# Gradient matmuls in one block, a later value projection, quantisation moved within VectorE's program, and identity turnings in TensorE's waits, in an eight-core memory-attention and FP4 feed-forward kernel

**Trace summary.** One profiled execution on the slowest core, in us unless ns is written; L12 is line 12 of the kernel. 1 busy time (PEld: TensorE's weight loads), 2 busy tenths in 40 slices (PEclk: granted clock), 3 DMA queues, 4 the chain that ended last, 5 costly groups with the idle time before them and its releaser, 6 DMA issues.

```text
span 308.4 us, 5361 instructions; the slowest of 8 cores (302.3 to 308.4 us)
## 1 busy us (share of the span) xinstructions
PE 283.7 (92%) x2009; PEld 241.3 (78%) x2009; DVE 229.3 (74%) x518; ACT 128.9 (42%) x322; POOL 106.7 (35%) x135
## 2 busy tenths in 40 slices
PE   7689999999999999779999999999999998997973
PEld 6477978899988999668887988878888876764652
DVE  2444998797659465796959789787937789999962
ACT  3643644854474333334252524245252332533320
POOL 3550475255225200142525535362514444110112
PEclk9966999999999999999999999999999998897979
DMA  5899020000000000000000000000000000000001
GB/s 149 221 319 279 28 70 0 3 0 0 2 0 2 0 3 1 2 0 0 2 0 2 1 2 0 2 0 2 1 2 0 2 1 2 0 1 2 16 1 51
DMA packets 8249, 9.03 MB, mean 29 GB/s; under 512 B 1888, under 2 KB 6688, under 8 KB 8224
## 3 DMA queue, kind: packets, MB, share of 16 engines
q1 hardware_dynamic: 8224, 8.69, 9.7%
HBM read 8.17 MB, written 0.52 MB: 28 GB/s over the span
## 4 chain that ended last, share of the span: by engine, by line
PE 38%; DVE 16%; issue 3%; ACT 1%; POOLq 0%; POOL 0%; DVEq 0%; ACTq 0%
PE bank L1230 8%; PE bank L1360 4%; PE bank L1326 4%; PE bank L1314 4%; PE bank L1257 4%; PE bank L1348 3%; PE bank L1549 3%; PE bank L1269 2%; PE bank L1334 2%; PE bank L1263 2%; PE bank L1306 2%; DVE U L1009 1%; DVE h_max L932 1%; DVE yT L1117 1%; DVE yT L942 1%
## 5 line engine op out<-in xcount | busy, mean ns | idle before, releaser
L434 POOL TENSOR_TENSOR W<-U,w 128x512 f32<-128x512 f32 x32 | 41.3, 1290 | 37.1 <-DVE U L1009 37.1
L1230 PE MATMUL bank<-wkv_high,cur_high 128*128 128x512 f32 x64 | 28.9, 452 | 2.2 <-DVE wkv_low L788 1.0
L1009 DVE SCALAR_TENSOR_TENSOR U<-U,gates,mom 128x256 f32<-128x256 f32 x64 | 30.9, 522 | 0.0
L996 DVE SCALAR_TENSOR_TENSOR mom<-mom,gates,bank 128x256 f32<-128x256 f32 x64 | 27.6, 472 | 2.7 <-PE bank L1360 2.6
L1230 PE MATMUL bank<-wkv_high,cur_low 128*128 128x512 f32 x64 | 26.0, 407 | 0.0
L1230 PE MATMUL bank<-wkv_low,cur_high 128*128 128x512 f32 x64 | 26.0, 406 | 0.0
L414 POOL TENSOR_TENSOR vrs<-vss,neghalf 128x4 f32<-128x4 f32 x8 | 9.2, 1144 | 44.5 <-DVE vss L891 44.5
L1029 DVE SCALAR_TENSOR_TENSOR dh<-dsl,bank 128x512 f32<-128x512 f32 x12 | 8.2, 686 | 19.1 <-PE bank L1269 19.1
L1377 PE MATMUL bank<-wgu,raw_gate 128*128 128x320 f32 (+1 forms) x64 | 22.4, 496 | 0.0
L398 POOL CAST cur_high<-yT 128x256 fp32r<-128x256 f32 x11 | 6.0, 542 | 46.0 <-PE bank L1230 28.3
L872 DVE TENSOR_TENSOR dp<-bank,lrg 128x512 f32<-128x512 f32 x16 | 11.0, 688 | 12.0 <-PE bank L1263 11.8
(11 more groups left out here) (200 smaller groups left out, 721.2 us busy)
## 6 DMA issues: line engine op xcount, KB each, us to landing
W<-L_attn_w_kv SPq DMA_DIRECT2D x2, 512.0 KB, 8.3
mom<-L_attn_w_combine SPq DMA_DIRECT2D x1, 1024.0 KB, 15.4
wq<-L_attn_w_q SPq DMA_DIRECT2D x1, 1024.0 KB, 15.6
raw_down<-L_ffn_w_down SPq DMA_DIRECT2D x1, 704.0 KB, 13.4
raw_gate<-L_ffn_w_gate SPq DMA_DIRECT2D x1, 640.0 KB, 7.8
raw_up<-L_ffn_w_up SPq DMA_DIRECT2D x1, 640.0 KB, 7.3
W<-L_attn_w_kv SPq DMA_DIRECT2D x2, 256.0 KB, 3.6
wgu<-window SPq DMA_DIRECT2D x1, 512.0 KB, 6.2
```

Source lines behind the costliest of these rows:

```text
L434: nc.gpsimd.tensor_tensor(W_v[:, h:h + 2, c, :], u, w01[:, None, :].broadcast_to([P, 2, 2 * DH]), ALU.add).then_inc(pool_W, 1)
L996: nc.vector.scalar_tensor_tensor(out=mom_v[:, h, :], in0=mom_v[:, h, :], scalar=gates_v[:, h, chunk:chunk + 1], in1=dW_bank[pair][c][:, e ...
L1009: nc.vector.scalar_tensor_tensor(out=u_new, in0=u_old, scalar=gates_v[:, H + h, chunk:chunk + 1], in1=mom_v[:, h, :], op0=ALU.mult, op1=AL ...
L1230: ins = mm(dst[:, :], cur_v[load % 2][x][:, k, :], w[y][:, k, c0:c0 + GW], start=(k == 0 and j == 0), stop=(stop and k == KD - 1 and j == ...
```

**Starting point.**

| | us |
|---|---|
| median of 3 runs (305.32 to 307.41) | 307.21 |
| the profiled execution, its own time | 310.17 |
| its span on the slowest core (core 1) | 308.4 |
| spans of its eight cores | 302.3 to 308.4 |
| TensorE busy on core 1 | 283.7 (92%) |
| VectorE busy on core 1 | 229.3 (74%) |
| ScalarE, GpSimd busy on core 1 | 128.9, 106.7 |

**Task.**

```python
ss = rmsnorm(seq, store_g);  lr = sigmoid(ss @ w_step) * 0.01          # per token and head
mom_gate, decay = sigmoid(chunk_mean(ss) @ w_mom), sigmoid(chunk_mean(ss) @ w_decay)   # chunks of 64 tokens
keys, values = split(ss @ w_kv)
# per head and chunk, the gradient of the loss of a two-layer memory:
loss = sum(mean((silu(k @ W0) @ W1 - v) ** 2) * lr)
momentum = scan(mom_gate, -grad);  updates = scan(1 - decay, momentum)   # over the chunks
vals = silu(q @ (W0 + updates0)) @ (W1 + updates1)                      # q = shifted rmsnorm(seq) @ w_q
x = layernorm(seq + (rmsnorm(vals) * (gamma + 1) * gate) @ w_combine)
# feed-forward, fp4() = blocks of 16 scaled by their maximum and rounded to a grid of 8 magnitudes
h = silu(fp4(x) @ fp4(w_gate).T) * (fp4(x) @ fp4(w_up).T)
out = layernorm(x + fp4(h) @ fp4(w_down).T)
```

**Patch.** TensorE: in every own step but the last, the gradients of head 3 are no longer issued after `retrieve_vT` but together with head 2's, ahead of `queries`, so that all four heads' gradients are one block. The value projection of the next step, `values(n+1)`, goes from ahead of the gradients to behind `retrieve_vT`, ahead of `combine` (steps 9 to 14; in step 8 it stays). A helper `keep_clock` issues turnings of the identity into a region that nobody reads: 12 at the start instead of 10, 4 after the turned keys, 6 ahead of `keys(0)`, 8 after `h1(0)`, 6 ahead of `values(0)`, 12 ahead of `down(0, 0)`, and 5 in `down(j, 0)` for j = 2 and 3, which there are issued ahead of the wait for the turned hidden values.

VectorE: the first half of piece 6 is made at the end of step 6 and its second half in step 7 ahead of piece 7, which thus lies in step 7; the own tiles' rates and gates are made in step 3. So nothing but `updates_forward(1)` stands between step 7 and step 8. In steps 8, 9, 10 and 12 the whole piece is quantised ahead of `hidden_gradient`. In steps 11 and 13 the rest of a token tile goes behind `retrieve_norm`.

ScalarE: the squares of the pieces move with them, in the own steps ahead of `one_more` and `retrieve_x`. In the tail the evacuations of the turned hidden values of tile 2 are put between the squares of tile 3.

```diff
@@ scalar
+                if n == N0 - 1:
+                    square_weights(n - 1)
...
-                    square_weights(n - 1)
+                    square_weights(n - 1 if n < N0 - 1 else n)
...
                     momentum_forward(1)
-                    square_weights(N0 - 1)
...
+                if n in QUANTISED_AT:
+                    square_weights(QUANTISED_AT[n])
                 if n < LAST:
                     one_more(n + 1)
                 if r >= 1:
                     retrieve_x(r - 1)
-                if n in QUANTISED_AT:
-                    square_weights(QUANTISED_AT[n])
...
+            square_hidden(3, 0)
             for s in range(2):
-                square_hidden(3, s)
-            for j in range(2, OWN):
-                for s in range(2):
-                    h_transposed(j, s)
+                h_transposed(2, s)
+            square_hidden(3, 1)
+            for s in range(2):
+                h_transposed(3, s)
@@ vector
+                if n == N0 - 1:
+                    go(extra)
                 if n > 0:
-                    piece = quantise_weights(n - 1)
+                    piece = quantise_weights(n - 1 if n < N0 - 1 else n)
                     go(piece, 4)
...
+                if n == OWN_RATES_AT + 1:
+                    dve.wait_ge(lr_act, 2)
+                    step_scale(PRE, T)
...
+                if n == N0 - 2:
+                    extra = quantise_weights(n)
+                    go(extra, 4)
             updates_forward(1)
-            go(piece)
...
-                piece = quantise_weights(QUANTISED_AT[n]) if n in QUANTISED_AT else iter(())
-                go(piece, 4)
+                if n in QUANTISED_AT:
+                    go(quantise_weights(QUANTISED_AT[n]))
...
-                if n < LAST:
-                    go(tokens)
-                go(piece)
                 scan(n, hg, 0, (0,))
                 if r >= 1:
                     retrieve_norm(r - 1)
+                if n < LAST:
+                    go(tokens)
@@ tensor
+            def keep_clock(region, count):
+
+                for _ in range(count):
+                    tr(region, ident[:, :], ident[:, :])
+
+            unused = b_logits[:, 0:P]
+            keep_clock(unused, 12)
             for k in range(KD):
                 pe.wait_ge(k_in[k], 16)
                 turned_keys(0, k)
+            keep_clock(unused, 4)
...
             tokens_to_columns(*XGROUPS[0])
+            keep_clock(unused, 6)
             keys(0)
             h1(0)
+            keep_clock(unused, 8)
...
             tokens_to_columns(*XGROUPS[1])
+            keep_clock(unused, 6)
             values(0)
...
-                if 0 < r < RLAST:
-                    values(n + 1)
                 pe.wait_ge(dve_dh1, n + 1)
...
-                weight_grads(n, 1, (0,))
+                weight_grads(n, 1)
                 if n < LAST:
                     queries(n)
...
                 if r >= 1:
                     retrieve_vT(r - 1)
-                if n < LAST:
-                    weight_grads(n, 1, (1,))
-                else:
+                if 0 < r < RLAST:
+                    values(n + 1)
...
             def down(j, s):
-                pe.wait_ge(f_hT[s], j + 1)
                 if s == 0 and j >= 2:
                     pe.wait_ge(f_y, LN_OPS * (j - 2) + 1)
+                    keep_clock(b_down[j % 2][:, 2 * P:3 * P], 5)
+                pe.wait_ge(f_hT[s], j + 1)
...
+            keep_clock(b_down[0][:, 2 * P:3 * P], 12)
             down(0, 0)
```

More of the change, by code:

```diff
@@ L250, in titans_attention_then_fp4_ffn @@
         CONSTS = 9
-        WARM_UP = 10
         def tile_rows(t):
@@ L1066, in _ @@
                     combine_low(*COMBINED_AT[n])
-            piece = quantise_weights(N0 - 1)
-            go(piece, 4)
-            updates_forward(1)
-            go(piece)
-            dve.wait_ge(lr_act, 2)
-            step_scale(PRE, T)
-            nc.vector.tensor_scalar(lrg_v[:, PRE:T, 1, :], lrg_v[:, PRE:T, 1, :], 0.5, 0.5, ALU.mult, ALU.add).then_inc(lr_set, 1)
-            dve.wait_ge(gate_act, CPT + 1)
-            chunk_gates(CH, NCH)
+                if n == OWN_RATES_AT + 1:
+                    dve.wait_ge(lr_act, 2)
+                    step_scale(PRE, T)
+                    nc.vector.tensor_scalar(lrg_v[:, PRE:T, 1, :], lrg_v[:, PRE:T, 1, :], 0.5, 0.5, ALU.mult, ALU.add).then_inc(lr_set, 1)
+                    dve.wait_ge(gate_act, CPT + 1)
+                    chunk_gates(CH, NCH)
+                if n == N0 - 2:
+                    extra = quantise_weights(n)
+                    go(extra, 4)
+            updates_forward(1)
             dve.wait_ge(lr_set, 3)
@@ L1379, in hidden_half @@
                 ins.then_inc(f_gu[s], 1)
-            for _ in range(WARM_UP):
-                tr(b_logits[:, 0:P], ident[:, :], ident[:, :])
+            def keep_clock(region, count):
[3 more added lines that the diff above has]
+            keep_clock(unused, 12)
             for k in range(KD):
@@ L1509, in _ @@
                     pe.wait_ge(act_th, n + 2)
-                weight_grads(n, 1, (0,))
+                weight_grads(n, 1)
                 if n < LAST:
                     queries(n)
-                if n == LAST:
-                    weight_grads(n, 1, (1,))
+                else:
                     hidden_half(0, 1, 1)
@@ L1520, in _ @@
                     retrieve_vT(r - 1)
-                if n < LAST:
-                    weight_grads(n, 1, (1,))
-                else:
+                if 0 < r < RLAST:
+                    values(n + 1)
+                if n == LAST:
                     pe.wait_ge(dve_m, 8 * RLAST + 2)
```

**Predicted.** TensorE bounds the steps and VectorE the tail until about 294 us; the slowest core sets the time. Profiled 310.17 - 4.2 start - 2.3 steps 8 and 9 - 4.4 own steps - 2.5 tail = 296.8 us; range 291.5 to 302.5.

**Effect.** Faster: a run takes 3.0% less time than it did.

The changed kernel takes 297.32 us (median of 4 runs, 296.9 to 298.39) beside 307.27 us for the kernel before on the same chip (305.32 to 307.41): a ratio of 0.970, 95% interval 0.965 to 0.974. The profiled execution took 296.90 us.

What follows compares the result with a forecast made beforehand.

Steps and rivals of the forecast that it cites:

- Start: Before step 1: added turnings hold the clock, so core 1's low stretch goes, 4.5 us less 0.3 for fillers: -4.2 us.
- Rival B: Start and tail: the turnings don't hold the clock; start +1.7, tail only -1.0, time 304.2 us; chance 0.07.
- Steps 8 and 9: TensorE's holes of 1.24 and 1.85 us shrink and `h1(10)` comes earlier: -2.3 us, bounds -1.2 and -3.1.
- Own steps: Steps 9 to 14: one gradient block and late `values` remove a switch and waits: -4.4 us, bounds -6.3 and 0.
- rival A: Own steps and step 8: new waits take half of the own steps' gain; time 300.2 us; chance 0.20.
- (b): Own step 12: the norm must be there when queries end, 199.5; just in time, 0.1 us to spare or lack.
- Tail: ScalarE's earlier evacuation of tile 2 and turnings let `down(2)` start sooner at full clock: -2.5 us, bounds -3.2 and +1.1.
- Rival D: Own steps: `residual` waits for a later combine and VectorE becomes the bound; slower, 316 us; chance 0.03.

Runs made afterwards that it cites:

- e1: The changed kernel without its turnings of the identity, but for the 10 at the start that were there before: 298.58 us, ratio 0.970.
- e12: The changed kernel without its turnings but for the 10 at the start, timed again beside the changed kernel with more rounds: 299.71 us, ratio 0.969.
- e11: The changed kernel, unedited, timed again: 297.07 us, ratio 0.960.
- e2: The kernel before with all turnings of the change and nothing else: 307.03 us, ratio 0.996.
- e3: The changed kernel with VectorE's quantisation and token tiles, and ScalarE's square, in the own steps where they were before: 302.58 us, ratio 0.981.
- e7: The changed kernel with `values` ahead of the gradients again, the four heads' gradients still one block: 306.29 us, ratio 0.989.
- e8: The changed kernel with head 3's gradients behind `retrieve_vT` again and `values` still late behind them: 299.79 us, ratio 0.969.
- e9: The changed kernel with ScalarE's order in the tail as before, turnings kept: 301.59 us, ratio 0.971.
- e4: The changed kernel with the rest of a token tile in steps 11 and 13 behind `residual` instead of behind the norm: 296.33 us, ratio 0.960.
- e10: The changed kernel with a token tile's three late operations divided, one behind the norm and two behind `residual`: 297.21 us, ratio 0.960.

**Why the prediction held, and where it did not.**

**Time**: 296.8 forecast, 297.3 measured. The terms of the sum came out less evenly than that: the own steps brought 1.1 us less than forecast, and 0.7 more at the start and 0.4 more in the tail made that up, which is luck.

**Start, forecast -4.2 on core 1**: -4.9 there, by the mechanism named: idle waits, then a low clock. `values(0)` to the second a1 turning is 18.5 us, as said. Rival B falls with e1, e12 and e11. The Trainium skill ("TensorE: Matmul & The Clock Gate", section "Part 4: PE-mode transpose") says that the full rate does not engage for turnings. On core 1 twelve turnings and nothing else came first, and the next four took 0.66 us, where eight at the low clock had taken 1.97 before; the clock had risen with nothing but turnings run, so the measurement decides against that rule here. (The rise is read from these lengths; the profile's column of the granted clock stands at 1.00 from 1.5 us on.)

The 4.2 us are one core's loss in one execution. The prediction allowed for that: it noted that the median before was "3.0 lower than the profiled time, which had core 1's long low stretch", and let the sum stand for the runs since the cores would then lie together. They do, and the changed kernel's profiled execution is 0.4 us under its median; the medians show 10.0 of the 13.3 us that core 1's span lost. What failed is the use of the term after that: the expectations of e1 (302) and e2 (301.5 to 302.5) put it into medians in full, and 298.6 and 307.0 came. By e11 and e12 all the turnings, in the tail too, are worth 2.6 us in the median, and by e2 only 0.4% where other low stretches remain.

**Steps 8 and 9, forecast -2.3**: `h1(10)` came 16.1 us after step 8's start before (135.75 less 119.64) and 14.0 after (128.73 less 114.75), -2.1. The cost that was named, the uncovered evacuation of the queries, is there with 0.73. The wait for `dh` was to grow by 0.25 and grew by 0.32, from 0.40 to 0.72. A wait of 0.38 is left ahead of `h1(10)`.

**Own steps, forecast -4.4**: -3.3. Steps 10, 12 and 14 gave 1.1, 1.0 and 0.8 for 1.0, 1.0 and 0.7, step 9 1.0 for 0.7 (2.5 less the 1.5 of the hole's 2.1 that step 8 didn't show), and step 12's 7.37 us agree with the 7.42 of the sum. The step of the prediction that failed is steps 11 and 13, in sign: +0.3 each for -0.5. The working saw the rest of the token tile behind the norm and charged it to the sixth momentum operation; the next thing behind it in VectorE's order is `retrieve_low`, whose `vT_low` ends the combine, 0.96 us late. The rule to take from it: an operation moved behind X delays everything from there to its old place, and the first reader to starve is the one to find. That is also rival A in a small way: a new wait took 1.6 us of the own steps' gain.

**What each part brings** was told as a list of terms, but they don't add. Steps 9 to 14 together (the table's steps 8 to 14 less step 8, which piece 7's move shortens in every new order of VectorE), at the full clock:

```
                             VectorE's own steps as before   VectorE's own steps new
TensorE order as before      106.0                           107.9
block alone                  not run                         108.3
late values alone            not run                         104.3
block and late values        105.7                           101.1
```

VectorE's order alone loses 1.9 us, TensorE's alone gains 0.3, both gain 4.9. (The 106.0 is the kernel before, the only one of the six with piece 7 ahead of step 8; what its move does to step 9 is thus in all three differences, and no run tells it apart. The other five have it alike: from 105.7 or 107.9 to 101.1 it is 4.6 or 6.8.) One chain explains it: gradients of heads 0 and 1, first quarter of the scan, norm, turnings, ScalarE's copy, combine. TensorE comes to the norm 1.6 us sooner with `values` moved, so VectorE must drop its 1.56 us ahead of the scan (e3: 1.18 us of waiting for `ax`); and the time is worth something only if `values` stands between the turnings and the combine (e7: 0.83 us of waiting for vT). The prediction had the first as a condition, "(b) ... Just in time, with 0.1 to spare or to lack", but costed the block at the second switch alone; e8 shows that it brings 2.7, since it gives the norm its time too.

**Tail, forecast -2.5**: -2.9 (69.1 to 66.2). `down(2)` takes 2.95 us and starts 53.0 us behind the start of step 15 (281.92 less 228.9) for 55.4 (294.66 less 239.3); `down(3)` starts 2.8 us nearer to it, as the chain of the working had it within 0.3. The turnings "beside the evacuation" were not what kept the clock: e9 had the five and still took 4.45 to 5.70 us on five of eight cores. ScalarE's order took the wait away, 1.2 us, and with it the low stretch, 1.7 us. `down(2)` itself started 2.4 us nearer to step 15's start, where the working had 1.6. The twelve turnings ahead of `down(0, 0)`, costed at nothing, do bring something: up to 1.1 us on a core (e12).

**Rival D** did not come: `residual` was not late. But its condition was nearly met. VectorE's idle time ahead of `dh` is gone in steps with a piece, and e4 to e10 show every further move on VectorE returning as a wait elsewhere.

**What to carry to other kernels.**

Moves that shorten the two sides of one chain, here TensorE's order and VectorE's, are to be costed and tried together: one alone lost 1.9 us, the other alone gained 0.3, both together gained 4.9. When an operation is moved on a full engine, list everything between its new and its old place with its reader; the first reader there is late, not the one that the move was made for. A low clock behind an idle wait is one core's loss in one execution, so its gain in the median is less than the profile of one core shows, and nothing where another wait later sends another core there.

**What the runs showed of the hardware.**

**VectorE beside GpSimd.** An operation of VectorE that reads two tensors in SBUF did not end until GpSimd's addition had. In e4, VectorE and then GpSimd:

```profile
177.84 1.40 DVE L947 SCALAR_TENSOR_TENSOR raw_gate<-qm,raw_gate 128x256 f32<-128x256 f32 x1
179.27 0.42 DVE L950 SCALAR_TENSOR_TENSOR raw_gate<-qm,raw_gate 128x256 f32<-128x256 f32 x1
```

```profile
177.67 1.29 POOL L433 TENSOR_TENSOR W<-U,w 128x512 f32<-128x512 f32 x1 [0.88 <-DVE U L1010]
```

The first ends at 179.24, 0.28 us after GpSimd's `W` (178.96); the like one behind it takes 0.42. In the changed kernel it took 0.94, and ended 0.29 us after a `W` that ran from 172.92 to 174.19. In step 12 there a pair of `U` took 1.64 us for 0.87, beside a `W` from 190.97 on. `mom`, which reads a matmul's bank, kept its 0.43 us each beside `W`, and so did a reduction with one tensor in SBUF its 0.51 (`qw_max` at 181.97, beside a `W` from 181.27 to 182.56). So the meeting costs VectorE 0.5 us in step 11 of the changed kernel and 1.0 in e4's, and it moves with the operation's place. Why it is so no run here isolates.

**The same wait did not bring the low clock on every core.** Two cores of one execution with the same idle 2.16 us went different ways (e9), and so did the cores' starts in e1 and e12, which are the same program: two of e1's lost ten us at the low clock, none of the eight profiled in e12. How much idle time is too much is therefore not told by one core or one execution.
